# A two-layer GCN followed by a two-layer relational GNN: GpSimd's row gathers are waited for in groups of four

## The chip, the cores and the metric

The kernel runs on one core of one Trainium2 chip. The metric is the device time of one execution in microseconds (us). A core has TensorE (PE, matmuls), VectorE (DVE), ScalarE (ACT), GpSimd (POOL), SyncE (SP, which here only issues plain transfers) and 16 DMA engines that all issuers share.

## What is computed

The graph has 3125 nodes with 128 features and 100000 edges sorted by destination; each edge has a source, a destination and one of 8 relation types. Stripped to what matters:

```python
edge_index = jnp.stack([src, dst])
x = _layernorm(x + gcn(x, ..., edge_index))            # two GCN layers
x = _layernorm(x + rgcn(x, ..., edge_index, edge_type_8))   # two relational layers

def _rgcn_layer(x, W, SW, b, src, dst, rel):
    xt = jnp.einsum('nd,rde->rne', x, W)      # 8 products of every node
    msg = xt[rel, src]                        # one row of 128 floats for each edge
    agg = jax.ops.segment_sum(msg, dst, num_segments=x.shape[0])
    return jax.nn.relu(agg + x @ SW + b)
```

The change lies in the two relational layers.

## The kernel before, in words

Nodes are padded to 25 tiles of 128. The two GCN layers fill roughly the first 520 us: counts of edges are made on TensorE out of one-hot matrices, stored, and multiplied with the features.

Each **relational layer** (the kernel calls them layers 2 and 3) splits its destination nodes in two.

- The first nodes (1152 in layer 2, 1536 in layer 3) are summed with matmuls from counts: `sum_product` (line 1280) multiplies a bf16 part of the features with a 512-wide piece of a count matrix, 75 of these for each pair of half blocks, and `end_quad` applies the weights. Layer 2 also makes the counts that both layers use (`strip_hots` on VectorE, `count_rstrip` on TensorE, `turn_counts` on ScalarE), and SyncE stores the 48 halves in DRAM (line 615). In layer 3 SyncE loads the 48 halves back (`load_half`, line 607), two at a time, as TensorE finishes with a pair.
- For the remaining nodes the **rows of the edges are gathered**. A table in DRAM (`table_rel0` for layer 2, `table_rel1` for layer 3) holds all 8 products of each node. For each chunk of 128 edges GpSimd issues one indirect DMA (line 742) that fetches 128 rows of 512 bytes. Eight chunks are a batch. `add_message` (line 1301) then multiplies each chunk with a one-hot matrix of the destinations and adds it into the current block in PSUM.

The batches go through a ring of `GATHERS = 6` buffers, three in the memory named `node_id` and three in that named `acc`. GpSimd's loop for both layers is short:

```python
for n in range(gathers[layer].slots):
    m = first_batch[layer] + n
    if m >= GATHERS:
        pool.wait_ge(batch_done, m - GATHERS + 1)
    pool.nop(nofuse=True)
    first, chunks = gathers[layer].chunks(n)
    for j in range(chunks):
        nc.gpsimd.indirect_dma_start(got[m % GATHERS][:, j, :], ...).then_inc(got_rows[m % GATHERS], 16)
```

So GpSimd waits only for a buffer to come free, that is, until TensorE is done with the batch six before. Layer 2 has 63 batches, 62 of 8 chunks and one of 5 (501 gathers); layer 3 has 51, 50 of 8 and one of 5 (405 gathers). Ahead of layer 2 GpSimd waits for all of `table_rel0` to be stored, ahead of layer 3 for all of `table_rel1` (semaphores `stored3`), which TensorE, VectorE, ScalarE and SyncE produce during layer 2 and just after it.

TensorE goes slot by slot, one slot for each batch. In a slot it issues that slot's share of the products (35 or 36 in most slots of layer 3, 16 to 27 in layer 2, beside 5 to 7 of `count_rstrip`) and puts the slot's messages between them: a message after each few products. Before the first message of a batch it waits for the batch's one-hots and for **all** of its rows (line 1298: `got_rows` at `rows_until[m]`). `rows_until[m]` is the value that the semaphore of the batch's buffer has once all rows of batch m have landed; each gather adds 16.

Of the kernel before, what the change touches and what calls it, by code (L numbers as in the profile page):

```python
# [11 lines left out]
CH = BATCH // P  # L12
# [44 lines left out]
PER_CHUNK = 4  # L57
BACK, WIN = 32, 64
GATHERS, ONEHOTS, HOTS, RINGS = 6, 4, 3, 4
QUAD = 4 * HALF  # L60
STAGES3 = 4

# [134 lines left out]
def gnn_kernel(nc, x, src, dst, rel, ctx_in, W1, b1, W2, b2, Wg, bg, Wb, w1, sl1, rb1, w2, sl2, rb2, out):  # L197
# [8 lines left out]
    with ExitStack() as stack:  # L206
# [3 lines left out]
        def sem(name):  # L210
            return stack.enter_context(nc.semaphore(name))
# [133 lines left out]
        got_rows = [sem(f"got_rows{u}") for u in range(GATHERS)]  # L345
# [73 lines left out]
        def gather_layers(slow):  # L419
            return range(0 if slow else 2, 4)  # L420
# [7 lines left out]
        def fast_tables_stored(eng):  # L428
            for s in range(FAST_STAGES):
                eng.wait_ge(stored[s], 16 * len(range(s, 2 * TILES, FAST_STAGES)))  # L430
# [26 lines left out]
        rows_until, counted = [], [0] * GATHERS  # L457
# [216 lines left out]
        @block.gpsimd  # L674
        def _(pool):
            nc.gpsimd.iota(strip_node[:, :], pattern=[[PAIR * P, GROUPS]], base=0, channel_multiplier=PAIR,
                           allow_small_or_imprecise_dtypes=True).then_inc(patterns_ready, 1)
            nc.gpsimd.iota(strip_row[:, :], pattern=[[PAIR, STRIPS]], base=0, channel_multiplier=0,
                           allow_small_or_imprecise_dtypes=True).then_inc(patterns_ready, 1)
            nc.gpsimd.memset(ident[:, :], 0.0).then_inc(pool_step, 1)  # L680
            pool.wait_ge(pool_step, 1)
            nc.gpsimd.affine_select(out=ident[:, :], in_=ident[:, :], compare_op=ALU.not_equal, fill=1.0, base=0,
                                    pattern=[[-1, P]], channel_multiplier=1).then_inc(ident_ready, 1)
            nc.gpsimd.iota(cell_h[:, :], pattern=[[1, RCELLS]], base=0, channel_multiplier=0,
                           allow_small_or_imprecise_dtypes=True).then_inc(patterns_ready, 1)
            nc.gpsimd.iota(each_h[:, :, :], pattern=[[1, P], [0, 2]], base=0, channel_multiplier=0,
                           allow_small_or_imprecise_dtypes=True).then_inc(patterns_ready, 1)
            nc.gpsimd.iota(batch_base[:, :], pattern=[[PER_CHUNK, CH]], base=-BACK, channel_multiplier=CH * PER_CHUNK,
                           allow_small_or_imprecise_dtypes=True).then_inc(patterns_ready, 1)

            def strip_gather(rows, g, which, table, done):
                nc.gpsimd.indirect_dma_start(rows[:, g, :].bitcast(i32), None, table.rearrange("(a e) -> a e", a=1),  # L692
                                             bass.IndirectOffsetOnAxis(ap=gather_at[:, which, g:g + 1], axis=1)).then_inc(done, 16)

            def fine_gathers(n):
                pool.wait_ge(bases_ready, 1 if n == 0 else 2)
                pool.nop(nofuse=True)
                for g in PREP_SETS[n]:
                    strip_gather(dst_rows, g, 0, dst, fine_loaded[n])

            def row_gathers(n):
                pool.wait_ge(starts_ready, n + 1)
                pool.nop(nofuse=True)
                for g in PREP_SETS[n]:
                    strip_gather(dst_rows, g, 1, dst, rows_loaded[n])
                    strip_gather(src_rows, g, 1, src, rows_loaded[n])

            fine_gathers(0)
            row_gathers(0)
            fine_gathers(1)  # L710
            for n in range(2, len(PREP_SETS)):
                fine_gathers(n)
                row_gathers(n - 1)
            row_gathers(len(PREP_SETS) - 1)
            for g in range(RGROUPS):
                strip_gather(rel_rows, g, 1, rel, rels_loaded)

            def rest_of(slow):
                if slow:
                    pool.wait_ge(edges_turned, CH)  # L720
                    nc.gpsimd.iota(node_id[:, :], pattern=[[1, NP + W]], base=0, channel_multiplier=0,
                                   allow_small_or_imprecise_dtypes=True).then_inc(nodes_ready, 1)
                else:
                    nc.gpsimd.iota(chunk_base[:, :], pattern=[[PER_CHUNK, EDGE_COLS]], base=-BACK, channel_multiplier=0,
                                   allow_small_or_imprecise_dtypes=True).then_inc(base_ready, 1)

                if not slow:
                    pool.wait_ge(edges_copied, CH)
                    for layer in (2, 3):
                        if layer == 2:  # L730
                            fast_tables_stored(pool)
                        else:
                            for u in range(STAGES3):
                                pool.wait_ge(stored3[u], 16 * len(range(u, 2 * TILES, STAGES3)))
# [7 lines that stand above are left out]
                                nc.gpsimd.indirect_dma_start(  # L742
                                    got[m % GATHERS][:, j, :], None, tables_rel[layer - 2],
                                    bass.IndirectOffsetOnAxis(ap=row_i[:, first + j:first + j + 1], axis=0)).then_inc(got_rows[m % GATHERS], 16)
                    return

                for loop, layer in enumerate(gather_layers(slow)):
                    table = table_gcn if layer < 2 else tables_rel[0]
                    tables_stored(pool, slow, layer)

                    def gather(n, u):
                        pool.wait_ge(idx_ready, n + 1)
                        pool.nop(nofuse=True)
                        for j in range(CH):
                            nc.gpsimd.indirect_dma_start(
                                msgs[u][:, j, :], None, table,
                                bass.IndirectOffsetOnAxis(ap=idx[:, u, j:j + 1], axis=0)).then_inc(gathered[u], 16)

                    with pool.Fori(0, PASSES) as p:
                        before_pass = loop * LOOP_BATCHES + p * NB  # L760
                        with pool.Fori(0, NB // 2) as k:
                            for u in range(2):
                                gather(before_pass + 2 * k + u, u)

                        for u in range(2):
                            pool.wait_ge(gathered[u], NB // 2 * CH * 16)
                        pool.wait_ge(window_free, LOOP_BATCHES + before_pass + NB + 2)
                        pool.nop(nofuse=True)
                        nc.gpsimd.inc_swdge_sem(gathered[0:2], [NB // 2 * CH * 16] * 2, mode="sub")
                        pool.sem_inc(passes_done, 1)  # L770

            pool.wait_ge(mode_ready, 1)
            branch(pool, rest_of)

        @block.scalar
        def _(act):
# [64 lines left out]
            def rest_of(slow):  # L841
# [76 lines left out]
                def end_quad(layer, i):  # L918
                    act.wait_ge(quad_summed, first_quad[layer] + i + 1)
                    nc.scalar.activation(tin[:, i * QUAD:(i + 1) * QUAD], ps[:, QUAD_BANK, 0:QUAD], ACT.Relu,  # L920
                                         bias=cols[:, 1 + layer:2 + layer]).then_inc(quad_out, 1)
# [92 lines left out]
        def _(pe):  # L1014
# [95 lines left out]
            def rest_of(slow):  # L1110
# [206 lines left out]
                def end_quad(layer, i):  # L1317
                    m, first = first_quad[layer] + i, 0 if layer == 2 else 4 * (i % 2)
                    pe.wait_ge(half_copied, first_pair[layer] + 2 * i + 2)
                    if m:  # L1320
                        pe.wait_ge(quad_out, m)
                    nc.tensor.matmul(ps[:, QUAD_BANK, 0:QUAD], layer_self[layer][:, :], layer_in[layer][:, i * QUAD:(i + 1) * QUAD],
                                     start=True, stop=False)
                    for r in range(R):
                        last = nc.tensor.matmul(ps[:, QUAD_BANK, 0:QUAD].rearrange("p (u d) -> p u d", u=4), layer_w[layer][:, r, :],  # L1325
                                                relsums[layer][:, first:first + 4, r * HALF:(r + 1) * HALF], start=False, stop=(r == R - 1))
# [622 lines left out]
```

## Time and profile before

| | us |
|---|---|
| median of 3 runs (lowest, highest) | 1731.0 (1726.52, 1734.9) |
| profiled execution, device time | 1726.98 |
| its span, first to last instruction | 1724.8 |
| TensorE busy | 1493.1 (87%) |
| GpSimd busy | 939.9 (54%) |
| VectorE busy | 770.5 (45%) |
| ScalarE busy | 539.6 (31%) |
| mean granted clock of TensorE | 0.955 of full |
| moved by DMA | 304.12 MB, mean 176 GB/s |

The busy shares are means over very different stages: GpSimd does nothing between about 80 us and 520 us, and is then at work to the end. What a wait on GpSimd costs has to be read from the two relational layers alone, from 520 us on, and from what its own gaps between instructions consist of.

### The profile page before, as it was taken

The numbers are of one execution on the slowest core, as the hardware profiler recorded it, in microseconds if no ns is written. First come the engines' busy times: TensorE is split into PE (matmuls) and PEld (weight loads), VectorE is DVE, ScalarE is ACT, GpSimd is POOL, SyncE is SP. The second block draws the span as 40 slices with busy tenths as digits, with TensorE's granted clock in tenths as the row PEclk, the third lists the DMA queues.
The fourth block names the chain that finished last, engine by engine and source line by source line (L and its number), as shares of the span: only waits on it lengthen the run. The fifth ranks groups of instructions, "written<-read, shape, count | busy, mean of one in ns | idle before, by whom it ended". The sixth has DMA issues, their size and how long they took to land.

```text
span 1724.8 us, 24747 instructions
## 1 busy us (share of the span) xinstructions
PE 1493.1 (87%) x9602; PEld 936.3 (54%) x9602; DVE 770.5 (45%) x2381; ACT 539.6 (31%) x761; POOL 939.9 (54%) x963
## 2 busy tenths in 40 slices
PE   1466579999987898999999989996899999999996
PEld 1344454444443555656665656563466666566665
DVE  8999942113365665657756566551000010011011
ACT  1365520000134555656646565541000000000010
POOL 6600000000007777777777777771777777777775
PEclk9997569999998999999999999998999999999998
DMA  4311344315354554646536454645655565555551
GB/s 131 112 78 77 154 172 180 126 77 218 127 195 152 187 178 166 223 165 222 214 134 250 178 210 169 222 167 214 228 207 206 206 214 206 206 207 213 206 207 49
DMA packets 70221, 304.12 MB, mean 176 GB/s; under 512 B 20692, under 2 KB 26558, under 8 KB 55892
## 3 DMA queue, kind: packets, MB, share of 16 engines
q1 hardware_dynamic: 39668, 240.09, 36.1%
q0 software_dynamic: 30432, 62.39, 12.1%
q8 instruction: 80, 1.31, 0.3%
q14 instruction: 41, 0.34, 0.1%
HBM read 175.46 MB, written 126.94 MB: 175 GB/s over the span
## 4 chain that ended last, share of the span: by engine, by line
PE 41%; POOL 32%; issue 11%; DVE 11%; DMA 3%; ACT 1%; POOLq 0%; DVEq 0%; SPq 0%; ACTq 0%
POOL acc L742 17%; PE ps L1280 15%; POOL node_id L742 14%; PE ps L1164 12%; DVE hot_mem L1557 8%; PE ps L1301 4%; PE ps L1194 2%; PE ps L1252 2%; PE ps L1339 2%; DMA acc<-table_rel,edges 1%; PE ps L1325 1%; DMA node_id<-table_rel,edges 1%; PE ps L1166 1%; POOL acc L692 0%; PE ps L1086 0%
## 5 line engine op out<-in xcount | busy, mean ns | idle before, releaser
L742 POOL DMA_INDIRECT node_id<-table_rel,edges x453 | 440.8, 973 | 562.7 <-DMA table_rel<-node_id 424.9
L742 POOL DMA_INDIRECT acc<-table_rel,edges x453 | 441.4, 974 | 172.3 <-issue 136.5
L1280 PE MATMUL ps<-blocks,raw 128*128 128x512 f16 x1350 | 409.5, 382 | 0.0
L1280 PE MATMUL ps<-blocks,dinv 128*128 128x512 f16 x1200 | 381.2, 381 | 13.3 <-issue 13.3
L904 ACT ACTIVATE blocks<-ps 128x800 f16<-128x800 f32 x384 | 317.4, 839 | 217.2 <-PE ps L1252 215.9
L1301 PEld LDWEIGHTS ps<-raw,node_id 128*128 128x128 f32 x1026 | 191.2, 192 | 90.7 <-issue 31.9
L1301 PEld LDWEIGHTS ps<-raw,acc 128*128 128x128 f32 x996 | 184.8, 192 | 88.8 <-issue 30.4
L1794 DVE TENSOR_SCALAR hot_mem<-cell_h,rel_cols 128x128 f16<-128x128 f16 x768 | 168.5, 276 | 137.9 <-PE ps L1252 135.8
L1280 PE MATMUL ps<-blocks,edges 128*128 128x512 f16 x600 | 228.4, 381 | 0.0
L1797 DVE TENSOR_SCALAR hot_mem<-cell_h,rel_cols 128x400 f16<-128x400 f16 x768 | 225.6, 335 | 0.0
L1252 PE MATMUL ps<-hot_mem 128*128 128x400 f16 x768 | 194.0, 339 | 19.4 <-ACT blocks L904 16.4
L1301 PE MATMUL ps<-raw,node_id 128*128 128x64 f32 (+10 forms) x1026 | 167.2, 247 | 22.1 <-DMA node_id<-table_rel,edges 22.1
L1301 PE MATMUL ps<-raw,acc 128*128 128x64 f32 (+9 forms) x996 | 162.4, 248 | 22.9 <-DMA acc<-table_rel,edges 22.9
L1280 PEld LDWEIGHTS ps<-blocks,raw 128*128 128x128 bf16 x1350 | 146.3, 115 | 66.1 <-issue 2.1
L1280 PEld LDWEIGHTS ps<-blocks,dinv 128*128 128x128 bf16 x1200 | 128.2, 112 | 92.3 <-issue 15.8
L1046 PE MATMUL ps<-hot_mem 128*128 128x50 f16 x1600 | 79.1, 213 | 104.8 <-DVE hot_mem L1557 95.6
L1557 DVE TENSOR_TENSOR hot_mem<-hot_mem,edges 128x2048 f16<-128x2048 f16 x200 | 165.0, 903 | 0.5
L1835 DVE TENSOR_TENSOR tin<-tin,xT 128x128 f32<-128x128 f32 (+3 forms) x16 | 5.9, 370 | 301.3 <-ACT tin L920 287.4
L1046 PEld LDWEIGHTS ps<-hot_mem 128*128 128x128 f16 x1600 | 69.8, 115 | 123.8 <-issue 94.2
L1252 PEld LDWEIGHTS ps<-hot_mem 128*128 128x128 f16 x768 | 74.8, 108 | 83.7 <-ACT blocks L904 30.5
L1164 PE MATMUL ps<-blocks,raw 128*128 128x512 f16 (+1 forms) x525 | 104.6, 364 | 2.5 <-issue 2.5
L795 ACT ACTIVATE blocks<-ps 128x800 f16<-128x800 f32 x100 | 83.3, 837 | 71.0 <-PE ps L1046 70.7
(177 smaller groups left out, 1201.1 us busy)
## 6 DMA issues: line engine op xcount, KB each, us to landing
rcounts<-blocks SPq DMA_DIRECT2D x48, 1600.0 KB
blocks<-rcounts SPq DMA_DIRECT2D x48, 1600.0 KB, 7.1
blocks<-counts SPq DMA_DIRECT2D x9, 3200.0 KB, 10.7
counts<-blocks SPq DMA_DIRECT2D x6, 3200.0 KB, 9.1
table_rel<-node_id SPq DMA_DIRECT2D x50, 256.0 KB, 2.1
table_rel<-xn SPq DMA_DIRECT2D x50, 256.0 KB, 2.3
node_id<-table_rel,edges POOLq DMA_INDIRECT x453
acc<-table_rel,edges POOLq DMA_INDIRECT x453
```

What stands on the lines that cost most here:

```text
L742: nc.gpsimd.indirect_dma_start(got[m % GATHERS][:, j, :], None, tables_rel[layer - 2], bass.IndirectOffsetOnAxis(ap=row_i[:, first + j:fir ...
L795: nc.scalar.activation(block_of(b)[:, :, at:at + 2 * PAIR * CH].rearrange("p t (u n) -> p t u n", u=2), ps[:, 2 * (h % 2):2 * (h % 2) + 2, ...
L904: nc.scalar.activation(to.rearrange("p t (b m) -> p t b m", b=2), ps[:, 2 * (k % 2):2 * (k % 2) + 2, 0:RCELLS].rearrange("p b (m t) -> p t ...
L1046: last = nc.tensor.matmul(ps[:, 2 * (h % 2) + c // CH, c % CH * GKEYS:(c % CH + 1) * GKEYS], low_hot[:, h % HOT_RING, c // 2, :, c % 2], c ...
L1164: nc.tensor.matmul(total, part, buffer_of(i)[:, t * n:(t + 1) * n], start=first, stop=False)
L1194: nc.tensor.matmul(ps[:, q % FAST_BANKS, :], xT[:, t * P:(t + 1) * P], wr1[:, 4 * h:4 * h + 4, :].rearrange("p r f -> p (r f)"), start=Tru ...
L1252: last = nc.tensor.matmul(ps[:, 2 * (k % 2) + c, 0:RCELLS], rlow_hot[:, k % HOTS, c, :], rcell_hot[:, k % HOTS, c, :], start=True, stop=True)
L1280: last = nc.tensor.matmul(ps[:, bank, 0:2 * HCOLS], part, half_pairs[u % 2][:, :, t * HCOLS:(t + 1) * HCOLS], start=(k == 0), stop=(k == T ...
L1301: last = nc.tensor.matmul(ps[:, GATHER_BANK, a - start_:b - start_], got[m % GATHERS][:, j, :], nodehot[:, m % ONEHOTS, j, a - base:b - ba ...
L1557: last = nc.vector.tensor_tensor(hot[:, u, :, :, :], each_h[:, 0:n, :].unsqueeze(1).to_broadcast([P, CH, n, 2]), keys.unsqueeze(2).to_broa ...
L1794: nc.vector.tensor_scalar(rlow_hot[:, u, c, :], cell_h[:, 0:P], rel_cols[:, 0, first + c:first + c + 1], 0.0, ALU.subtract, ALU.is_equal)
L1797: last = nc.vector.tensor_scalar(rcell_hot[:, u, c, :], cell_h[:, :], rel_cols[:, 1, first + c:first + c + 1], 0.0, ALU.subtract, ALU.is_e ...
```

## The change

After each four gathers, and after the last of a batch, GpSimd waits until the rows of those gathers (and so of all before them in this buffer) have landed, then issues an instruction that does nothing, and only then goes on. Nothing is added to or taken from any other engine, and the gathers are the same ones in the same order.

```diff
@@ -57,6 +57,8 @@
 PER_CHUNK = 4
 BACK, WIN = 32, 64
 GATHERS, ONEHOTS, HOTS, RINGS = 6, 4, 3, 4
+
+BURST = CH // 2
 QUAD = 4 * HALF
 STAGES3 = 4
 
@@ -742,6 +744,9 @@
                                 nc.gpsimd.indirect_dma_start(
                                     got[m % GATHERS][:, j, :], None, tables_rel[layer - 2],
                                     bass.IndirectOffsetOnAxis(ap=row_i[:, first + j:first + j + 1], axis=0)).then_inc(got_rows[m % GATHERS], 16)
+                                if j % BURST == BURST - 1 or j == chunks - 1:
+                                    pool.wait_ge(got_rows[m % GATHERS], rows_until[m] - 16 * (chunks - 1 - j))
+                                    pool.nop(nofuse=True)
                     return
```

GpSimd's instructions at the start of layer 2, before (a row is a run of like instructions; what stands in brackets is waited for ahead of it):

```order
L742 DMA node_id<-table_rel0,edges 128x128 [waits stored3,stored4,stored2,stored5,stored1,edges_copied,stored0]
L742 DMA node_id<-table_rel0,edges 128x128 x23
L742 DMA acc<-table_rel0,edges 128x128 x24
L742 DMA node_id<-table_rel0,edges 128x128 [waits batch_done]
L742 DMA node_id<-table_rel0,edges 128x128 x7
```

The first six batches are 48 gathers with no wait between them; after that one wait for `batch_done` stands ahead of each eight. The same place in the changed kernel (line 744 is the same gather; `got_rows0` is the semaphore of the first buffer, and so on):

```order
L744 DMA node_id<-table_rel0,edges 128x128 [waits stored3,stored4,stored2,stored5,stored1,edges_copied,stored0]
L744 DMA node_id<-table_rel0,edges 128x128 x3
L744 DMA node_id<-table_rel0,edges 128x128 [waits got_rows0]
L744 DMA node_id<-table_rel0,edges 128x128 x3
L744 DMA node_id<-table_rel0,edges 128x128 [waits got_rows0]
L744 DMA node_id<-table_rel0,edges 128x128 x3
L744 DMA node_id<-table_rel0,edges 128x128 [waits got_rows1]
```

Every fourth gather is now followed by a wait for its own rows. The passage from layer 2 to layer 3 in the changed kernel, again GpSimd:

```order
L744 DMA node_id<-table_rel0,edges 128x128 [waits got_rows1,batch_done]
L744 DMA node_id<-table_rel0,edges 128x128 x3
L744 DMA node_id<-table_rel0,edges 128x128 [waits got_rows2]
L744 DMA acc<-table_rel1,edges 128x128 [waits got_rows2,stored3_3,batch_done,stored3_2,stored3_0,stored3_1]
L744 DMA acc<-table_rel1,edges 128x128 x3
```

The last batch of a layer has five gathers, so it is a group of four and a group of one, each with its wait; the second of these waits is joined with those for the table of layer 3.

## Rows read from the trace of the kernel before

**Rows 1.** All instructions of line 742, with the ends of GpSimd's idle times
```profile
L742 POOL DMA_INDIRECT node_id<-table_rel,edges x453: 940/944/1667, 520.3 to 1684.1; - x151
L742 POOL DMA_INDIRECT acc<-table_rel,edges x453: 940/944/1983, 552.7 to 1711.5; - x151
...
  DMA table_rel<-node_id: 424.9, 1
  issue: 274.0, 899
  DMA table_rel<-xn: 34.5, 1
  PE ps L1301: 1.5, 5
```

**Rows 2.** Windows, gathering in layers 2 and 3: PE, PEld, DVE, ACT, POOL busy; clock
```profile
520.00:1166.70 646.70, 591.20 (x3464) 378.34 (x3463) 397.10 (x1649) 356.76 (x475) 493.98 (x501) 0.98 0.53 190
1202.10:1711.60 509.50, 488.77 (x2901) 313.54 (x2899) 55.59 (x149) 35.81 (x54) 386.33 (x405) 1.00 0.56 203
```

**Rows 3.** Timeline of POOL, last gathers of six batches: start us, us, what
```profile
531.26 1.09 POOL L742 DMA_INDIRECT node_id<-table_rel,edges  x1 [0.31 <-issue]
...
591.77 0.94 POOL L742 DMA_INDIRECT node_id<-table_rel,edges  x1 [0.30 <-issue]
...
723.96 0.94 POOL L742 DMA_INDIRECT node_id<-table_rel,edges  x1 [0.30 <-issue]
...
1016.66 0.94 POOL L742 DMA_INDIRECT acc<-table_rel,edges  x1 [0.30 <-issue]
...
1533.02 0.95 POOL L742 DMA_INDIRECT acc<-table_rel,edges  x1 [0.30 <-issue]
...
1705.10 0.94 POOL L742 DMA_INDIRECT acc<-table_rel,edges  x1 [0.30 <-issue]
```

**Rows 4.** Timeline of PE, first messages that waited for these batches, and the last
```profile
534.07 1.95 PE L1301 MATMUL ps<-raw,node_id 128*128 128x4 f32 x16 [3.19 <-DMA node_id<-table_rel,edges]
...
594.34 0.41 PE L1301 MATMUL ps<-raw,node_id 128*128 128x64 f32 x2 [0.84 <-DMA node_id<-table_rel,edges]
...
729.12 0.41 PE L1301 MATMUL ps<-raw,node_id 128*128 128x64 f32 x2 [0.51 <-DMA node_id<-table_rel,edges]
...
1020.06 0.41 PE L1301 MATMUL ps<-raw,acc 128*128 128x64 f32 x2 [2.71 <-DMA acc<-table_rel,edges]
...
1540.03 0.40 PE L1301 MATMUL ps<-raw,acc 128*128 128x60 f32 x2 [1.54 <-DMA acc<-table_rel,edges]
...
1707.78 1.97 PE L1301 MATMUL ps<-raw,acc 128*128 128x64 f32 x16 [2.23 <-DMA acc<-table_rel,edges]
...
1714.89 2.37 PE L1301 MATMUL ps<-raw,acc 128*128 128x64 f32 x10 [5.03 <-DMA acc<-table_rel,edges]
```

**Rows 5.** Chain that ended last, in order of time: start us, us, what
```profile
1198.86 2.55 DMA table_rel<-xn
...
1202.14 1.46 POOL acc L742
...
1711.54 3.21 DMA acc<-table_rel,edges
```

**Rows 6.** All waits of PE for gathered rows: us in total, times, longest us
```profile
PE ps L1301 <- DMA acc<-table_rel,edges: 22.9, 13, 5.0
PE ps L1301 <- DMA node_id<-table_rel,edges: 22.1, 13, 4.6
```

**Rows 7.** Windows of 10 us in layer 3, last columns: clock, DMA share, GB/s
```profile
1240.00:1250.00 10.00, 8.30 (x48) 4.87 (x46) 0.00 (x0) 0.00 (x0) 7.56 (x9) 1.00 0.86 342
1250.00:1260.00 10.00, 10.00 (x66) 6.90 (x63) 0.90 (x2) 0.37 (x1) 7.56 (x9) 1.00 0.18 53
```

**Rows 8.** The same view, two windows in which TensorE's granted clock was 0.50
```profile
1714.80:1725.00 10.20, 3.06 (x12) 2.50 (x12) 2.07 (x8) 0.77 (x2) 0.00 (x0) 0.50 0.05 15
172.00:237.00 65.00, 32.19 (x624) 28.01 (x624) 62.27 (x78) 33.34 (x41) 0.00 (x0) 0.50 0.35 146
```

## The prediction, made before the changed kernel was run

> **What bounds the kernel now.** I read the views in this order: where GpSimd's gathers start and what its idle time consists of, then the busy times of the two gathering stretches, then single waits for rows, last the chain of waits at the ends of the layers.
>
> The first view gives the bound [rows 1]. GpSimd issues 453 gathers into each of two memories, 906 in all. Each of them takes 0.944 us in the median and never less than 0.940. Of the idle time before them, 424.9 us lie ahead of the first gather and 34.5 us between the layers; all the rest is 274.0 us of "issue" in 899 gaps, 0.30 us each, in which GpSimd waits for nobody. TensorE held it up 5 times, for 1.5 us together, so the wait for a free buffer costs nothing today. The 501 gathers of layer 2 run from 520.3 to about 1167 us, and the 405 of layer 3 from 1202.1 to 1711.5 us: 646.7 / 501 = 1.29 and 509.5 / 405 = 1.26 us a gather [rows 2]. This is a chain of instructions with no slack: GpSimd's 54% on the page is an average with a front part in which it has nothing to do.
>
> TensorE looks like the bound by its busy share (591.2 of 646.7 us, 488.8 of 509.5 [rows 2]), and it is nearly one: it has 9.4 us of work in each of the 63 slots of layer 2, and 9.6 us in each of the 51 of layer 3, against 10.3 and 10.0 us that GpSimd needs for a batch. But it waited 26 times for rows that had not landed [rows 6], while GpSimd never waited for it to speak of. So a microsecond more on GpSimd is a microsecond more in the time, in both layers, and all of it.
>
> **What one new wait costs.** The change adds no gather. In place of a gap of 0.30 us after every fourth gather, GpSimd now idles from the end of that gather until its rows have landed, and then until the next gather gets going.
>
> *Landing.* The trace shows it where TensorE stood waiting for the last rows of a batch; I take the start of the message less the end of the batch's last gather [rows 3, 4]. The first of the 17 such waits in layer 2 gives 534.07 - 532.35 = 1.72 us, the last 1020.06 - 1017.60 = 2.46, the slowest 729.12 - 724.90 = 4.22, the quickest 594.34 - 592.71 = 1.63; the mean of the 17 is 2.16. Of the nine in layer 3 two are quick (1707.78 - 1706.04 = 1.74, and the very last, 2.40), and seven lie between 5.2 and 6.1 with a mean of 5.74, as 1540.03 - 1533.97 = 6.06. A message starts some 0.14 us after the landing (the last gather landed at 1711.54 + 3.21 = 1714.75 [rows 5], its message began at 1714.89 [rows 4]), which comes off: 2.02 us in layer 2; 1.93 or 5.60 in layer 3.
>
> *Restart.* The rows of table_rel1 landed at 1198.86 + 2.55 = 1201.41 and the next gather began at 1202.14 [rows 5]: 0.73 us, the same wait and the same empty instruction as the new ones have. The gap of 0.30 us that stood there goes: +0.43 net.
>
> So a wait costs 2.02 + 0.43 = 2.45 us in layer 2 and 1.93 + 0.43 = 2.36 in a quiet stretch of layer 3. What the first gather after a wait takes is open: the one above took 1.46 us instead of 0.94 [rows 5]. As bounds, nothing, or 0.5 us each; I take nothing, since it came after a long idle time, and gathers in mid-stream reach 1.98 at times too [rows 1].
>
> The Trainium skill ("DMA: Bandwidth & Descriptors", the section on the anatomy of one SWDGE DMA) gives about 2.0 us plus the bytes over 436 GB/s, most of it the receipt of the last write; for 64 KB that is 2.15 us from the issue, 1.2 after a 0.94 us instruction. By it, as an estimate, the 226 waits below would add 226 x (1.21 + 0.43) = 370 us, for 2097. The rows say 2.7 to 3.2 us from the start of the instruction where nothing else is moving, so the sum goes by them.
>
> **How many.** Layer 2: 62 batches of eight give two waits each, the last batch of five gives two, 126. Layer 3: 50 x 2 + 2 = 102. The last wait of each layer adds nothing, because the landing that it waits for was already waited for by TensorE and ends the layer. 125 and 101 are left.
>
> **Layer 2:** 125 x 2.45 = 306 us. The stores of the counts run beside it, and are in the mean of the 17.
>
> **Layer 3:** 101 x 2.36 = 238 us, and an extra for the loads of the counts. These come in pairs; a window with a pair moves 342 GB/s, the next one 53 [rows 7], so a pair occupies the DMA engines for some 10 us, and a landing of 5.2 to 6.1 us is one that falls into it. 22 pairs come after the layer's gathers have begun. Four gathers, a slow landing and the restart are 4 x 1.25 - 0.3 + 5.6 + 0.73 = 11 us, about as long as a pair, so a pair slows one wait: 22 x (5.60 - 1.93) = 81 us. Bounds: no wait slow, 0; two per pair, 161. Layer 3 adds 319 us.
>
> **TensorE** has the same work. Its slots were about 10 us long and become 10.3 + 2 x 2.45 = 15.2 in layer 2 and 10.0 + 2 x 3.16 = 16.3 in layer 3. It will do its 9.5 us, run out, and stand idle about 6 us before the first message of the next batch. After idle times its clock falls: after the 5.03 us of waiting at the end the granted clock is 0.50, 1.2 GHz, for all that is left [rows 4, 8]. A cold start of a few microseconds costs half of itself, some 2 us, and leaves 11.5 us of work in a slot of 15 to 16. I cost this at nothing; the cover is 3.7 us a slot. ScalarE and VectorE are at 55 to 61% in layer 2 and drop.
>
> **Between the layers** and after the last gather: 34.5 and some 10 us of TensorE, ScalarE and stores as before; TensorE arrives early rather than late, so -3 to +5 us, taken as 0.
>
> **Sum:** 306 + 319 = 625. The profiled execution had a span of 1724.8 and a time of 1727.0 us; 1727 + 625 = 2352 us. The median of the runs shown is 4 us above the profiled one, inside their spread; I predict 2352.
>
> **Rivals.**
>
> 1. *Landing is cheaper than the waits of TensorE show*, since it only waits where it is late. Against it: 17 values, most of them 1.6 to 2.1. With the shortest, 1.63 - 0.14 = 1.49, and no loads in the way: 226 x (1.49 + 0.43) = 434, giving 2161. This is also where the skill's figure above points. Chance 0.09.
>
> 2. *TensorE becomes the bound, at half clock.* While layer 2 waits, TensorE is busy 60% of the time with breaks. The trace has a stretch of 65 us in which it was busy for 49% and stayed at 0.50 [rows 8]. Were it to stay at 1.2 GHz, a slot would take 2 x 9.4 = 18.8 and 19.2 us, more than 15.2 and 16.3: 63 x 18.8 + 51 x 19.2 = 2164 us in place of the 646.7 + 509.5 + 625 = 1781, so 2735. It decides from 1.6 times the present work on. Against it: as the bound TensorE would have no break left, and wherever it is dense in these layers the clock is 0.98 to 1.00 [rows 2]. A mixture, cold for longer than I think, is what the upper end of the range is for. Chance of the full case 0.07. The skill ("TensorE: Matmul & The Clock Gate", on HAM oscillation) describes this: a loop whose every step waits for a DMA starts each step cold. By that rule alone the slots are 11.5 us and the sum stands; no row here shows a whole layer of such steps.
>
> 3. *Two slow waits per pair of loads, and stores of layer 2 that hit more often* than in the 17: +80 in layer 3 and 125 x 0.5 in layer 2, 2495. Chance 0.12.
>
> 4. *The other side: not slower.* If the rows were down before GpSimd asks, a wait would be passed at once, as the waits for a free buffer are, and fewer gathers in flight could then spare TensorE its 45.0 us of waiting for rows [rows 6]: 1727 to 1682. This is decided by one thing, whether rows land within the 0.30 us gap that is there anyway. The shortest of 26 landings is 1.49 us. That the change doesn't do what it says is excluded by the order of GpSimd's instructions, which has the wait for the same buffer's rows after each fourth gather. Chance 0.02.
>
> **How the numbers follow.** The forecast has 0.70 and spans 2260 to 2450: below, a landing 0.3 us shorter in each wait (-70) or hardly any slow one among the loads; above, longer first gathers (0.3 us each, +68) or a few more slow landings. The range of 2240 to 2490 takes in most of rival 3 and leaves out 1, 2 and 4. A measurement of this kernel can tell about 0.5% from no change, which is 9 us; all cases but the fourth are slower by hundreds. Faster 0.01, within 0.5% 0.01, slower 0.98.
>
> **What would show it in the changed profile.** GpSimd: the same 906 gathers at 0.94 us; 678 gaps of 0.30 us and some 226 of 2.7 us, released by DMA, the gaps of layer 3 in two kinds, near 2.7 and near 6. Layer 2's gathers should run over some 953 us, layer 3's over some 829. GpSimd's share of the chain should rise, with DMA's, and TensorE's nearly vanish. TensorE should wait over 100 times for rows, and its mean clock fall below 0.955. I am wrong if the gaps are near 1.9 us (rival 1), if GpSimd waits for TensorE's messages (rival 2), or if gathers after a wait take much over 0.94 us.

## The result, and the profile after

The changed kernel takes 2363.0 us (median of 10 runs, 2348.8 to 2376.0) against 1730.8 us: ratio 1.366, 95% interval 1.363 to 1.369. The prediction was 2352 us, in a range of 2240 to 2490. The profiled execution has a span of 2354.8 us and a device time of 2356.9.

First the view that answers to [rows 1]: all gathers (line 744 is the old line 742), and what ended GpSimd's idle time before them.

```profile
L744 POOL DMA_INDIRECT node_id<-table_rel,edges x453: 938/944/1888, 517.9 to 2303.5; - x151
L744 POOL DMA_INDIRECT acc<-table_rel,edges x453: 938/944/1667, 564.6 to 2341.6; - x151
its engine sat idle before it (us, times) until:
  DMA table_rel<-node_id: 422.5, 1
  DMA node_id<-table_rel,edges: 340.1, 110
  DMA acc<-table_rel,edges: 331.9, 109
  issue: 242.4, 683
  DMA table_rel<-xn: 28.4, 1
```

The instruction itself is unchanged, 0.944 us in the median. New are 219 idle times that end when gathered rows land, 672 us together; 683 gaps of "issue" are left of 899. Of the 226 waits that count, the other seven stand among "issue" (five, four of them longer than 4 us) and under a matmul of TensorE (two).

Then the two layers as windows, from the start of a layer's first gather to the start of its last, the answer to [rows 2] (columns: length, busy us of PE, PEld, DVE, ACT, POOL, granted clock, DMA share, GB/s):

```profile
517.80:1504.40 986.60, 701.26 (x3512) 427.47 (x3511) 399.69 (x1652) 360.99 (x480) 486.07 (x500) 0.85 0.35 125
1533.80:2341.60 807.80, 564.80 (x2901) 342.52 (x2899) 55.30 (x149) 35.71 (x54) 384.85 (x405) 0.84 0.36 128
```

Measured in this way, layer 2's gathers take 986.6 us instead of 646.4 (+340), layer 3's 807.8 instead of 509.4 (+298). The pause between the layers, from the start of the last gather of one to the start of the first of the other, is 29.4 us instead of 35.4, the first gather comes 2.5 us earlier, and from the last gather to the end it is 13.2 us in both. 340.2 + 298.4 - 6.1 - 2.5 = 630 us, which is the whole difference of the two profiled executions (2356.9 - 1727.0). TensorE's share of these windows falls from 91 and 96% to 71 and 70%, and its clock with it.

The timeline of GpSimd shows both kinds of wait (start us, us, what, idle before it and its releaser), here around one pair of loads of layer 3:

```profile
1679.98 0.94 POOL L744 DMA_INDIRECT node_id<-table_rel,edges  x1 [2.31 <-DMA acc<-table_rel,edges]
1681.23 0.94 POOL L744 DMA_INDIRECT node_id<-table_rel,edges  x1 [0.30 <-issue]
1682.47 0.94 POOL L744 DMA_INDIRECT node_id<-table_rel,edges  x1 [0.30 <-issue]
1683.72 0.94 POOL L744 DMA_INDIRECT node_id<-table_rel,edges  x1 [0.30 <-issue]
1691.18 0.94 POOL L744 DMA_INDIRECT node_id<-table_rel,edges  x1 [6.52 <-DMA node_id<-table_rel,edges]
1692.43 0.94 POOL L744 DMA_INDIRECT node_id<-table_rel,edges  x1 [0.31 <-issue]
```

```profile
1681.65 0.80 SPq L609 DMA_DIRECT2D blocks<-rcounts  x2
```

A quiet wait is 2.3 us long. The next one falls behind the two loads that SyncE issued at 1681.65, and lasts 6.52 us. After it the waits are back at 2.3 us. The chain that ended last splits such a gap in two: the landing, counted here from the start of the gather, and the restart. First a quiet wait, then the one behind the loads (start us, us, what):

```profile
1669.81 2.42 DMA acc<-table_rel,edges
...
1672.98 0.94 POOL acc L744
...
1683.72 6.73 DMA node_id<-table_rel,edges
...
1691.18 0.94 POOL node_id L744
```

The rows land at 1672.23 and 1690.45 us, and the next gather starts 0.75 and 0.73 us later. What differs is the landing alone. What TensorE does meanwhile (us, times, longest us):

```profile
PE ps L1306 <- DMA acc<-table_rel,edges: 251.0, 50, 9.4
PE ps L1306 <- DMA node_id<-table_rel,edges: 249.5, 53, 9.7
```

It now waits 103 times for rows, 500 us in all, where it waited 26 times and 45 us [rows 6]. At the pair of loads above it stood for 8.73 us, and its clock shows it in three windows in a row:

```profile
1680.00:1688.00 8.00, 8.00 (x48) 4.97 (x47) 0.26 (x1) 1.06 (x1) 3.75 (x4) 1.00 0.70 259
1688.00:1696.00 8.00, 0.78 (x4) 0.17 (x2) 2.59 (x7) 0.29 (x1) 3.77 (x4) 0.88 0.55 216
1696.00:1704.00 8.00, 6.49 (x29) 3.91 (x30) 0.00 (x0) 0.00 (x0) 3.77 (x4) 0.69 0.14 41
```

The chain that ended last, by engine, before and after:

```profile
PE 41%; POOL 32%; issue 11%; DVE 11%; DMA 3%; ACT 1%; POOLq 0%; DVEq 0%; SPq 0%; ACTq 0%
```

```profile
DMA 32%; POOL 28%; issue 17%; PE 15%; DVE 8%; ACT 0%; POOLq 0%; DVEq 0%; SPq 0%; ACTq 0%
```

DMA goes from 3% to 32%, TensorE from 41% to 15%. GpSimd's share fell, though its part in us grew (28% of 2354.8 us against 32% of 1724.8). From 600 to 1500 us, TensorE has under 3% of the chain in the changed kernel.

### The profile page after: what moved, and what is told of

Its sections match the earlier page's. It is cut to its first block, busy times and chain, and to the rows that moved or that the text cites. A ratio compares the mean times of both kernels' runs of the same rounds, so it can differ in the third digit from the quotient of the medians.

```text
span 2354.8 us, 24975 instructions
## 1 busy us (share of the span) xinstructions
PE 1669.9 (71%) x9602; PEld 1007.0 (43%) x9602; DVE 771.4 (33%) x2381; ACT 541.1 (23%) x761; POOL 932.3 (40%) x963
## 4 chain that ended last, share of the span: by engine, by line
DMA 32%; POOL 28%; issue 17%; PE 15%; DVE 8%; ACT 0%; POOLq 0%; DVEq 0%; SPq 0%; ACTq 0%
DMA node_id<-table_rel,edges 16%; DMA acc<-table_rel,edges 15%; POOL node_id L744 14%; POOL acc L744 14%; PE ps L1169 9%; DVE hot_mem L1562 5%; PE ps L1199 2%; PE ps L1285 1%; PE ps L1306 1%; PE ps L1171 0%; DMA blocks<-rcounts 0%; PE ps L1344 0%; POOL acc L694 0%; PE ps L1091 0%; DMA xT<-in_src,gather_at 0%
## 5 line engine op out<-in xcount | busy, mean ns | idle before, releaser
L1285 PE MATMUL ps<-blocks,raw 128*128 128x512 f16 x1350 | 460.8, 424 | 0.0
L1285 PE MATMUL ps<-blocks,dinv 128*128 128x512 f16 x1200 | 421.1, 416 | 14.8 <-issue 14.8
L909 ACT ACTIVATE blocks<-ps 128x800 f16<-128x800 f32 x384 | 318.6, 838 | 485.0 <-PE ps L1257 484.3
L1306 PE MATMUL ps<-raw,node_id 128*128 128x64 f32 (+10 forms) x1026 | 191.4, 275 | 249.5 <-DMA node_id<-table_rel,edges 249.5
L1306 PE MATMUL ps<-raw,acc 128*128 128x64 f32 (+9 forms) x996 | 183.6, 274 | 251.2 <-DMA acc<-table_rel,edges 251.0
L1306 PEld LDWEIGHTS ps<-raw,node_id 128*128 128x128 f32 x1026 | 213.9, 220 | 344.6 <-issue 292.0
L1306 PEld LDWEIGHTS ps<-raw,acc 128*128 128x128 f32 x996 | 205.0, 217 | 341.8 <-issue 289.9
L1285 PE MATMUL ps<-blocks,edges 128*128 128x512 f16 x600 | 249.3, 416 | 0.0
L1257 PE MATMUL ps<-hot_mem 128*128 128x400 f16 x768 | 221.4, 379 | 15.2 <-ACT blocks L909 12.5
L919 ACT ACTIVATE raw<-ps 128x512 f32<-128x512 f32 x24 | 25.2, 1052 | 376.9 <-PE ps L1285 376.9
```

Of the source, the lines that this page charges most:

```text
L909: nc.scalar.activation(to.rearrange("p t (b m) -> p t b m", b=2), ps[:, 2 * (k % 2):2 * (k % 2) + 2, 0:RCELLS].rearrange("p b (m t) -> p t ...
L919: nc.scalar.activation(relsums[layer][:, at:at + 2, :].rearrange("p h (r d) -> p h d r", r=R), ps[:, u % 2 if layer == 3 else SUM_BANK, 0: ...
L1257: last = nc.tensor.matmul(ps[:, 2 * (k % 2) + c, 0:RCELLS], rlow_hot[:, k % HOTS, c, :], rcell_hot[:, k % HOTS, c, :], start=True, stop=True)
L1285: last = nc.tensor.matmul(ps[:, bank, 0:2 * HCOLS], part, half_pairs[u % 2][:, :, t * HCOLS:(t + 1) * HCOLS], start=(k == 0), stop=(k == T ...
L1306: last = nc.tensor.matmul(ps[:, GATHER_BANK, a - start_:b - start_], got[m % GATHERS][:, j, :], nodehot[:, m % ONEHOTS, j, a - base:b - ba ...
```

## Experiments

The theory: GpSimd's gathers are one serial chain without slack, and each new wait puts the landing of its own rows and the restart into it. The rivals: the added instructions themselves cost; the work of TensorE, at a lowered clock, sets a part of the time; the slow waits have another cause than the loads and stores.

### The empty instructions without the waits

```diff
                                 if j % BURST == BURST - 1 or j == chunks - 1:
-                                    pool.wait_ge(got_rows[m % GATHERS], rows_until[m] - 16 * (chunks - 1 - j))
                                     pool.nop(nofuse=True)
```

> The 228 empty instructions stay, the waits go. Theory: gaps of 0.30 us everywhere, 1727 to 1740 us. Rival (the added instructions cost, 2.8 us each): near 2360 us.

Measured: 1726.9 us against 1726.8 for the kernel before, ratio 1.000 (0.999 to 1.001). The empty instructions cost nothing that can be told apart from zero, and every gap is 0.30 us again.

### The waits kept, but for the batch before

Asking for the group of four before, inside the same batch, was not measured: both groups add to one semaphore, so its value doesn't tell which of them has landed. The batch before has a semaphore of its own.

```diff
-                                    pool.wait_ge(got_rows[m % GATHERS], rows_until[m] - 16 * (chunks - 1 - j))
+                                    if n:
+                                        pool.wait_ge(got_rows[(m - 1) % GATHERS], rows_until[m - 1])
                                     pool.nop(nofuse=True)
```

> The same number of waits and empty instructions at the same places, but each wait asks for the rows of the batch before, so at least four gathers, up to eight, stay in flight. Theory (a wait costs the landing of its own rows plus the restart): rows asked for after the fourth gather have had 5.0 us more to land than quiet ones need, and slow ones (landings of up to 7.4 us after the gather's end) stick out by at most 2 or 3 us, at some of 45 loads and stores: 1727 to 1790 us. Rival (the price is that of a wait that has to be kept as such): near 2360 us.

Measured: 1744.2 us, ratio 1.009 (1.007 to 1.011). Waits at the same places, all but those of each layer's first batch, cost 15 us in place of 632 when what they ask for is one batch old. This is the view of all gathers again:

```profile
  issue: 261.0, 847
  DMA table_rel<-xn: 35.0, 1
  DMA node_id<-table_rel,edges: 18.9, 31
  DMA acc<-table_rel,edges: 14.4, 24
```

Only 55 idle times still end with a landing, 33 us together. Those 33 include the 0.30 us that would be there anyway. From first to last gather, layer 2 takes 649.1 us and layer 3 524.3: nearly all of the 15 us lie in layer 3, where landings behind a pair of loads are so late that they stick out over four gathers.

### Half as many waits

```diff
-BURST = CH // 2
+BURST = CH
```

> One wait for each batch, 112 that count in place of 226. Theory: half of the waits, each at about the same price (2.7 us net in layer 2, 2.9 in layer 3 or less as a pair of loads is hit less often): 1727 + 62 x 2.7 + 50 x 2.9 = about 2040 us, 2010 to 2070. Rival (TensorE at a low clock bounds the changed kernel): the time falls by less than half of the 632 us, since TensorE's work stays: 2150 or more.

Measured: 2090.1 us, ratio 1.208 (1.205 to 1.211): 50 us slower than expected, outside the 2010 to 2070, and below the rival's 2150. The direction is the theory's, but a wait is dearer here, 194.4 / 62 = 3.1 us in layer 2 and 181.1 / 50 = 3.6 in layer 3, not 2.7 and 2.9 (read from the profiled execution, which took 2098.8 us). The quiet waits are hardly dearer (median gap 2.39 us, 2.31 in the change). I had scaled the slow waits down with the number of waits, and that was wrong: in layer 3 gaps over 4 us are still 21, for 22 pairs of loads.

### A wait after every gather

```diff
-BURST = CH // 2
+BURST = 1
```

> A wait after every gather, 904 that count. Theory: 904 x 2.0 us for quiet landings, and some 100 to 250 us for loads and stores: 3640 to 3800 us. Rival (a wait's price depends on the four gathers queued ahead of it): a single gather lands sooner, and the time stays below 3300 us.

Measured: 3731.1 us, ratio 2.159 (2.155 to 2.164), inside the expected 3640 to 3800. A wait adds 1105.3 / 500 = 2.2 us in layer 2 and 918.7 / 404 = 2.3 in layer 3. The price of a quiet wait does not depend on how many gathers are queued ahead. The median landing, counted from the start of the gather, is 2.5 us in all three kernels with waits of one, four and eight.

Taking 2.01 us (the median gap of 2.31 less 0.30) for each wait, what is left over is this, in us:

| | waits inside layer 2, layer 3 | added, layer 2 | less 2.01 each | added, layer 3 | less 2.01 each |
|---|---|---|---|---|---|
| a wait each 8 | 62, 50 | 194 | 70 | 181 | 81 |
| each 4 (the change) | 125, 101 | 340 | 89 | 298 | 95 |
| each 1 | 500, 404 | 1105 | 100 | 919 | 107 |

The remainder grows far less than the number of waits: by a third in layer 3 and by less than a half in layer 2, for eight times as many waits. For layer 3 it is some 4 to 5 us for each of the 22 pairs of loads. That it comes from the stores and loads is what the next experiment tests.

### Loads and stores of an eighth of the size

```diff
-sp.dma_start(halves[r], rcounts_dram[j, :, :]).then_inc(halves_loaded[r], 16)
+sp.dma_start(halves[r][:, 0:800], rcounts_dram[j, :, 0:800]).then_inc(halves_loaded[r], 16)
...
-sp.dma_start(rcounts_dram[made.number[j], :, :], halves[made.buffer[j]]).then_inc(halves_stored[made.buffer[j]], 16)
+sp.dma_start(rcounts_dram[made.number[j], :, 0:800], halves[made.buffer[j]][:, 0:800]).then_inc(halves_stored[made.buffer[j]], 16)
```

> The changed kernel, but SyncE stores and loads only the first 800 of the 6400 columns of each half of the counts, in layers 2 and 3 (the sums over counts are then not the reference's). Theory: slow landings vanish and all 226 waits cost the quiet price of 2.0 us: 1727 + 458 = 2185 us, 2170 to 2215. Rival (slow landings come from something else than these transfers): 2300 to 2363 us.

Measured: 2182.1 us, 181 us less than the changed kernel, and 3 us from what was expected. Layer 2 takes 903.5 us and layer 3 722.9, that is 2.06 and 2.11 us a wait. The idle times that ended with a landing are now nearly all quiet:

```profile
  DMA node_id<-table_rel,edges: 258.3, 109
  DMA acc<-table_rel,edges: 257.6, 108
```

515.9 / 217 = 2.38 us each, where the change has 672.0 / 219 = 3.07. In the terms of the table above, 6 us are left over in layer 2 in place of 89, and 11 in layer 3 in place of 95. So the slow waits do come from these transfers. Some 10 us of the 181 are not from waits: the pause between the layers shrank too, 19.9 us from the last gather of layer 2 to the first of layer 3 in place of 29.4.

### Less work for TensorE, after the change and before it

```diff
+                    if c == 1:
+                        return
                     part = parts[:, c, t, :] if layer == 2 else parts3[c][:, t * D:(t + 1) * D]
```

Of the three bf16 parts of the features, `c`, the middle one is left out of the sum products of both layers; the edit is the same in both kernels.

> The changed kernel without a third of the sum products (those of the middle bf16 part) in both relational layers, some 5 of TensorE's 7.8 us of products in a slot of layer 3 remaining. Theory (TensorE is covered, whatever its clock): the time stays within 10 us of the changed kernel's 2363. Rival (TensorE at a lowered clock sets part of the time): 2300 us or less.

> The kernel before without the same third of the sum products. Theory (the chain of gathers alone sets the time, TensorE with its busy share of 91 to 96% in these layers does not): 1715 to 1730 us. Rival (TensorE is the bound before the change and the new waits are partly covered by it): 100 us or more less, near 1600.

Measured: 2357.6 us with the waits (2352.6 to 2360.9), ratio 1.364 (1.362 to 1.366), against 1.366 for the change. Without them 1728.8 us, ratio 1.0005 (0.999 to 1.002). The windows of layers 2 and 3 in the kernel before with the lighter TensorE (same columns):

```profile
520.00:1166.00 646.00, 527.82 (x3009) 346.09 (x3008) 393.83 (x1644) 355.94 (x475) 495.00 (x496) 0.93 0.53 190
1202.00:1711.00 509.00, 402.95 (x2295) 274.90 (x2294) 54.58 (x145) 35.51 (x53) 386.60 (x402) 0.88 0.56 202
```

86 us of matmul time are gone from layer 3 and 63 from layer 2, and the kernel takes as long as before; GpSimd's gaps are still 0.30 us. Single pieces move by some us: layer 2's gathers took 5.5 us longer in this execution, the pause behind them 4.4 us less. TensorE's 91 to 96% was not the bound, and after the change it is covered even at a clock of 0.85 (0.80 on average in the run with less work).

### Fewer gathers in layer 2

Since gathers set the time, I tried whether 128 more nodes by counts pay.

```diff
-    USED, MADE = 36, 48
+    USED, MADE = 40, 48
```

> The kernel before with USED = 40 in place of 36: in layer 2 the first 1280 nodes go by counts, not the first 1152, so 469 gathers are left of 501, and TensorE gets two more pairs of half blocks. Theory (the chain of gathers sets the time, with TensorE close behind): GpSimd saves 32 x 1.29 = 41 us; TensorE has 150 products of 0.216 us and one more end of a block, +35, less 34 messages, -8: 591 + 27 = 618 us of work in what would be 606 us of gathers, so it becomes the bound and takes 12 us back: 1700 us, 1690 to 1715. Rival (TensorE bounds the kernel before already): 27 us more, 1755.

Measured: 1742.2 us against 1729.0, ratio 1.008 (1.007 to 1.010): neither what I expected nor the rival. In this kernel GpSimd's 469 gathers still take 638.7 us; it now waits for TensorE, and the pause before layer 3 grows from 34.5 to 55.9 us.

```profile
  issue: 264.5, 863
  DMA table_rel<-xn: 55.9, 1
  PE ps L1301: 30.3, 9
```

From 600 to 1180 us TensorE and its products carry this kernel's chain, and the gathers' own instructions have under 5% of it; in the one before they had 45% from 600 to 1166 us. I had added up TensorE's busy time in layer 2 as if the rest of each slot were free for it. The result speaks against it: layer 2's gathers are 7.7 us shorter instead of 29, and what TensorE still has to do after them is 21 us longer. Which of its waits inside a slot (for the counts of ScalarE and VectorE, for the ends of blocks) makes the difference I did not take apart. So the bound of the kernel before is GpSimd, with TensorE right behind it in layer 2, and its split was the better one.

## Why the prediction was right

**GpSimd's chain is the bound, and all of what it gains shows.** Shown: 630 of 630 us are found between its gathers and the pauses at their ends, and taking 149 us, a seventh, of TensorE's time in these layers away leaves the kernel before where it was and the changed one within 6 us. The gap of 0.30 us is what is replaced, and the empty instruction is free.

**The price of a quiet wait** was too high: 2.36 us net in layer 3, measured 2.01. The step at fault is the landing. I took it from the places where TensorE stood waiting, and TensorE stands waiting where rows are late, so that sample leans to the slow side; its most frequent values, 1.6 to 1.7 us, less 0.14, were the right ones. Landing plus restart by these is 1.57 + 0.73 = 2.30 us, the measured gap. The restart of 0.73 us was right, and the first gather after a wait is hardly longer than others (0.956 us mean against 0.947 in layer 3, 0.987 against 0.964 in layer 2).

**Layer 3:** predicted 319 (238 quiet, 81 for loads), measured 298 (203 and 95). One slow wait for each pair of loads was right: 24 gaps are over 4 us, for 22 pairs and what goes on at the start of the layer. Most of them are 5.5 to 7 us long, 4 us over a quiet one.

**Layer 2:** predicted 306, measured 340 (251 quiet, 89 for stores). The term that was too small is the stores: 39 gaps are over 3 us. The 17 waits seen before have as large a share of slow ones, but not the slowest. A gap of 3 us means a landing of 2.3, and 5 of the 17 were longer than that. But the longest of the 17 took 4.08 us (4.22 - 0.14), while 19 of the 125 gaps are over 5 us, a landing of over 4.3. Why the sample has none of these is open. That eight of the 17 fall into the first 90 us of the layer does not explain it: 6 of the 48 halves are stored in that time, near the 6.7 that an even spread would give. The two errors, quiet waits too dear and stores too cheap, nearly cancel. That the total lies within 11 us of the measured one is in part luck; the range was built from the same terms and would have held either alone.

**Between the layers** I had taken 0, in a band of -3 to +5 us; it is -6. That TensorE has no backlog when the last rows land would explain it, and the lighter TensorE shortened this pause too (30.1 us in place of 34.5 before, 26.9 in place of 28.4 after), but no run isolates it.

**TensorE's clock** fell, as forecast, to 0.85 and 0.84 in the two layers. It costs nothing, since a slot's work grows to 701 / 63 = 11.1 us in slots of 15.7, and 565 / 51 = 11.1 in slots of 15.8. What the Trainium skill ("TensorE: Matmul & The Clock Gate", on HAM oscillation; HAM is its name for the clock gate) describes, a loop whose steps each wait for a DMA and start cold, is what the windows from 1680 to 1704 us show once. Its cost stays inside the slack here. Rival 2 would have needed 2735 us.

**Rival 1**, a cheaper landing, was right in direction: the landing is 0.36 us shorter than I took it, not the 0.44 of its case, and the loads are there. In the price of a quiet wait this rival was nearer than the forecast, and the recorded sign hid that. It names gaps near 1.9 us for the rival, but 1.92 is its net price; its gap would be 1.49 + 0.73 = 2.22 us, beside 2.31 measured and 2.66 forecast. Its total failed, 2161 us, as it had no slow waits.

The Trainium skill's figure ("DMA: Bandwidth & Descriptors", the anatomy of one SWDGE DMA) of about 2.15 us for 64 KB compares with a measured median of 2.5 us from the start of the gather to the landing. As an estimate, the 0.35 us between them, times 226, are 80 us. **Rival 4** fell: the shortest gap at any of the 226 waits is 2.19 us, so the landing is never inside the 0.30. **Rival 3** got its stores right in sign (+34 of the +62 it allowed), but not its second slow wait per pair.

Of the signs, one did not come: GpSimd's share of the chain that ended last was to rise, and it fell from 32 to 28%. The new time went to the landings and to the issue gaps.

## What to carry to other kernels

An engine that is busy 54% of the whole can still be the bound. What decides it is whether its gaps in the stage at hand are all its own issue gaps, and whether anyone it feeds ever waits. A wait for one's own transfer, on the engine that issues the next, cost the landing and the restart every time here, whatever the size of the group, while waits for the batch before cost 15 us in all, since at least four gathers, 5 us of issuing, lay between a gather and its wait, and a quiet landing takes 1.6. If only a limit on what is in flight is wanted, wait for an earlier group. And prices read from places where someone was seen waiting are prices of the late cases. The minimum and the most frequent value belong beside the mean.

## What the runs showed of the hardware that I had not expected

- The number of gathers queued ahead of a wait does not change a quiet landing: 2.5 us from the start of the last gather to its landing, in the median, for groups of one, four and eight.
- In the kernels with waits after groups of four or eight, a gap of 1.48 us (once 1.37) in place of 0.30 stands ahead of the same eight gathers, always the second of a batch, the first five of them 80 gathers apart (batches 14, 24, 34, 44, 54, then 84, 94 and 104, counted from 0). Here one from the change:

```profile
894.41 0.94 POOL L744 DMA_INDIRECT node_id<-table_rel,edges  x1 [7.44 <-DMA acc<-table_rel,edges]
896.84 0.94 POOL L744 DMA_INDIRECT node_id<-table_rel,edges  x1 [1.48 <-issue]
898.08 0.94 POOL L744 DMA_INDIRECT node_id<-table_rel,edges  x1 [0.30 <-issue]
```

  They make 9 us together. With a wait after every gather, the same eight gathers stand behind gaps of 4.2 to 4.5 us, where the median is 2.3. They do not occur where gathers stay in flight: before the change, with empty instructions alone, with the lagged wait. With fewer gathers in layer 2, where GpSimd also ran dry a few times, one of them occurs. What they are stays open.
- A gather's own instruction takes no longer when its DMA is stuck behind a load of the counts: the gathers ahead of the 24 longest gaps of layer 3 took 0.94 or 0.95 us each. Contention of the transfers slowed GpSimd here only where it waited for them.
